# Making the first half's maxima between the matmuls of the last projection stage

## The chip, the cores and the metric

The kernel runs on one core of one Trainium2 chip. The metric is the time of the whole program on the device, in microseconds (us). Before the change it is 3143.72 us, the median of three runs (3142.24 to 3146.02).

## The reference

A block of cross attention and a gated feed-forward, all in float32, for 8 batches of 1024 rows of 512 columns, with 16 heads of 32:

```python
q = split_heads(layernorm(x) @ Wq.T); k = split_heads(ctx @ Wk.T); v = split_heads(ctx @ Wv.T)
scores = where(mask, einsum('bhqd,bhkd->bhqk', q, k) / sqrt(32), -inf)
x = x + merge_heads(softmax(scores) @ v) @ Wo.T
y = layernorm(x); y_prev = y shifted by one row (zeros first)
r = sigmoid((mu_r * y + (1 - mu_r) * y_prev) @ W_r)
k = square(relu((mu_k * y + (1 - mu_k) * y_prev) @ W_k))
out = x + r * (k @ W_v)
```

## The kernel before

Three programs run one behind the other, each in a block of its own; between two blocks all engines meet at a barrier.

**Projections (`project`).** There are 16 stages, n = 0 to 15, one for each batch i and half j of 512 rows. A stage turns c (TensorE transposes into the two banks `t_bank`; ScalarE copies the high part, VectorE subtracts for the low part), then makes 4 blocks of Q, 4 of K and 4 of V. A block is 12 matmuls of 128x512 (`products`, L36: three products of high and low halves for each of 4 chunks) into one of six banks `p_bank`. Q and K leave a bank as two halves, high by ScalarE (L277) and low by VectorE (L341), V by a VectorE copy (L353). The wait for `bank_free` ahead of a block asks for the bank of six blocks earlier. Between these blocks TensorE turns the x of the next stage; the last stage has none. SP stores Q and K (L143, two DMAs of 1 MB each), and V (L147, four of 256 KB) when the stage's blocks are out. GpSimd raises the variance of each stage to -0.5.

**Attention (`attend`).** A group is four heads of one batch: 32 groups, each in two halves of 512 queries, so NH = 64 halves. For a group, SP loads the high and low rows of Q and K one above the other into `q_stack` and `k_stack` (six DMAs of 256 KB, and for each of four heads three of 128 KB and one of the mask row), so that one matmul over 97 rows gives the scores. Two more rows of `q_stack` hold the negative maximum of each query as high and low part, against rows of ones in `k_stack`; over 99 rows a matmul gives scores less their maximum, and ScalarE takes Exp of them (L672).

The maxima of half t are made ahead in 32 tiles: TensorE computes a 128x512 tile of scores (L601), and VectorE reduces it to 128 maxima (L686). When all are there VectorE combines them (L698), TensorE turns them (L605), VectorE splits them into two halves (L691, L693), and SP sends them as two DMAs into `q_stack` (L487, `set_maxima`). The written order `fills` lists these tiles and turns; the turn of half t stands behind the fifth tile of half t + 1. Before the change the first 38 entries (32 tiles of half 0, five of half 1, the turn of half 0) run alone, at L610. Then half n has 32 units; a unit is one score matmul (L562), followed by the fills that `fills_at` gives to it: 42 in half 0, and about 33 in the others. Four times in a half TensorE gathers the weighted values (16 matmuls, L574), and once the sums (L586).

SP's program of the attention begins with eight small DMAs that copy ones into the stacks (L529, L530; GpSimd writes the ones first, L630), then loads group 0, V of group 0, group 1, V of group 1 and two weights of the third program, then waits for the maxima of half 0, and then goes through the halves. At the start of half n it sends loads of a later group, stores results and calls `set_maxima(n + 1)`. Every DMA is issued by SP and all share one hardware queue.

**Feed-forward (`finish`)** is the third program, unchanged.

Of the kernel before, what the change touches and what calls it, by code (L numbers as in the profile page):

```python
# [6 lines left out]
F32 = mybir.dt.float32  # L7
# [6 lines left out]
P = 128  # L14
# [15 lines left out]
def products(nc, out, stat, mov):  # L30
# [29 lines left out]
def project(nc, x, ctx_in, weights, mask, ident, identity_made, q_half, k_half, v_rows, mask_rows):  # L60
# [5 lines left out]
    with ExitStack() as ctx:  # L66
# [6 lines left out]
        nat = [sb(f"nat{k}", [P, C, D]) for k in range(3)]  # L73
# [9 lines left out]
        v_out = sb("v_out", [P, TT, D])  # L83
        stats = sb("stats", [P, TT, 6])
# [32 lines left out]
        v_stored = sem("v_stored")  # L117
        block = ctx.enter_context(nc.Block())

# [9 lines left out]
        def _(sp):  # L129
# [8 lines left out]
            def store(i, j):  # L138
# [26 lines left out]
            with sp.Fori(0, B - 1) as i:  # L165
                for j in range(NB):
# [4 lines left out]
                    store(i, j)  # L171
            for j in range(NB):
                store(B - 1, j)
# [3 lines left out]
            sp.wait_ge(mask_stored, 16 * G)  # L177

        @block.tensor
        def _(pe):  # L180
# [27 lines left out]

            def stage(i, j, ahead, begin=False):
                n = NB * i + j  # L210

                turn_c(i, j, range(2))
                for k, first, src in ((0, 0, xT), (1, C, cT)):
                    pe.wait_ge(t_free, weight_turns(1) + C + 2 if begin and k == 1 else turns(i, j, first) + (2 + C))
                    for o in range(C):
                        pe.wait_ge(bank_free, n * PB + (first + o + 1))
                        products(nc, p_bank[(first + o) % 6][:], lambda s, c: w[k][s][:, c, o * P:(o + 1) * P],
                                 lambda s, c: src[s][:, c, :]).then_inc(projected, 1)
# [8 lines left out]
                for tt in range(TT):  # L227
                    pe.wait_ge(bank_free, n * PB + (2 * C + tt + 1))
                    products(nc, p_bank[(2 * C + tt) % 6][:], lambda s, c: cT[s][:, c, tt * P:(tt + 1) * P],
                             lambda s, c: w[2][s][:, c, :]).then_inc(projected, 1)  # L230
# [12 lines left out]
            stage(B - 1, 1, None)  # L243

        @block.gpsimd
        def _(pool):
# [3 lines left out]
            with pool.Fori(0, NB * B) as n:  # L250
# [44 lines left out]
        def _(dve):  # L295
# [58 lines left out]

            moments_of(0, 0)
# [11 lines left out]
            stage(B - 1, 1, None)  # L367

def attend(nc, q_half, k_half, v_rows, mask_rows, inverse_rows, ident, attended, weights, nat, loaded):
# [7 lines left out]
    with ExitStack() as ctx:  # L377
# [7 lines left out]
        NH = NB * NG  # L385
        COLS = HG * TT
        TILES = COLS * NB
        RING = 3
        MRING = 4
        LAG = 5  # L390
        AHEAD = 14
# [11 lines left out]
        q_stack = [sb(f"q_stack{p}", [STACK + 2, NB, HG, BLK], F32R) for p in range(2)]  # L403
        k_stack = [sb(f"k_stack{p}", [STACK + 2, HG, L], F32R) for p in range(2)]
# [3 lines left out]
        part_max = [sb(f"part_max{p}", [P, COLS, NB]) for p in range(2)]  # L408
        neg_max = sb("neg_max", [P, COLS])
        max_half = [sb(f"max_half{s}", [COLS, P], F32R) for s in range(2)]  # L410
# [8 lines left out]
        ones_made = sem("ones_made")  # L419
# [29 lines left out]
        fills = []  # L449
        for t in range(NH):  # L450
            fills += [("tile", t, k) for k in range(LAG)] + ([("turn", t - 1, 0)] if t else [])
            fills += [("tile", t, k) for k in range(LAG, TILES)]
        fills.append(("turn", NH - 1, 0))
        last_tile = [fills.index(("tile", t, TILES - 1)) for t in range(NH)]
        turned = [fills.index(("turn", t, 0)) for t in range(NH)]

        begin = [turned[0] + 1]
        begin += [min(turned[n] + 1 + AHEAD - LAG, len(fills)) for n in range(1, NH)] + [len(fills)]

# [5 lines left out]
        def _(sp):  # L465
            def load_q(g, j):
                p = g % 2
                for row, s in enumerate((0, 0, 1)):
                    sp.dma_start(q_stack[p][row * DH:(row + 1) * DH, j, :, :].bitcast(F32),
                                 q_half[s][g, :, j * BLK:(j + 1) * BLK].rearrange("(h d) t -> d h t", h=HG)  # L470
                                 ).then_inc(q_loaded[p][j], 16)

            def load_k(g, h):
                p = g % 2
                for row, s in enumerate((0, 1, 0)):
                    sp.dma_start(k_stack[p][row * DH:(row + 1) * DH, h, :].bitcast(F32),
                                 k_half[s][g, h * DH:(h + 1) * DH, :]).then_inc(k_loaded[p][h], 16)
                sp.dma_start(k_stack[p][STACK - 1:STACK, h, :].bitcast(F32), mask_rows[g].rearrange("(a k) -> a k", a=1)
                             ).then_inc(k_loaded[p][h], 16)
# [4 lines left out]
            def set_maxima(t):  # L484
                sp.wait_ge(m_free, turned[t] + 1)
# [40 lines left out]
            sp.wait_ge(ones_made, 1)  # L526
            for p in range(2):
                for j in range(NB):
                    sp.dma_start(q_stack[p][STACK - 1:STACK, j, :, :].bitcast(F32), prob[j][0:1, :, :]).then_inc(ones_set, 16)  # L529
                    sp.dma_start(k_stack[p][STACK:STACK + 2, :, j * BLK:(j + 1) * BLK].bitcast(F32), prob[j][0:2, :, :]  # L530
                                 ).then_inc(ones_set, 16)
            load_q(0, 0)
            for h in range(HG):
                load_k(0, h)
            load_q(0, 1)
            load_v(0)
# [663 lines left out]
```

## Time and profile before

| | us |
|---|---|
| median of three runs | 3143.72 |
| the profiled execution | 3143.51 |
| its span | 3141.7 |
| TensorE matmuls busy | 3039.7 |
| VectorE busy | 2167.1 |
| GpSimd busy | 1772.7 |
| ScalarE busy | 1553.1 |

The span runs from the first to the last instruction that the profiler records; the rest of the execution lies around it. The projections fill it up to 606 us, the attention up to 2352, the feed-forward the rest. PE is TensorE's matmuls and PEld its weight loads, DVE is VectorE, ACT ScalarE, POOL GpSimd, SPq the queue from which SP issues DMAs. L12 is line 12 of the kernel before. A matmul's duration includes its way through the array, so consecutive ones overlap; their distance is read from their starts. The granted clock of TensorE is given as a share of 2.4 GHz.

### The profile page before, as it was taken

To read this page: it belongs to the slowest core of one execution; us is meant where nothing else is said; L and a number is where in the kernel's file an instruction comes from. 1 tells how busy PE (TensorE), PEld (TensorE's weight loads), DVE (VectorE), ACT (ScalarE), POOL (GpSimd) and SP (SyncE) were. 2 spreads that over 40 slices of the span, in tenths; PEclk is the share of its full clock that TensorE was granted. 3 is DMA by queue.
4 is the path that set the end of the run, shared out by engine and by line. 5 is a ranking of instruction groups with operands and counts; after the bars stand their busy time and mean duration, and the time that the engine had idled before them with its cause. 6 is when DMAs were issued, how large, how long until landed. Compare 5 with 4: busy or idle time off the path is not lost. (4 is left out here: it accounts for less than half of the span.)

```text
span 3141.7 us, 46798 instructions
## 1 busy us (share of the span) xinstructions
PE 3039.7 (97%) x16048; PEld 2007.1 (64%) x16048; DVE 2167.1 (69%) x3801; ACT 1553.1 (49%) x2894; POOL 1772.7 (56%) x1353
## 2 busy tenths in 40 slices
PE   8999999789999999999999999999986999999998
PEld 6888888545555555555555555555535888888887
DVE  5444455277777777777777777777726777777875
ACT  3222222136666666666666666666653433433442
POOL 0000000049999999999999999999971222222120
PEclk9999999879999999999999999999987999999999
DMA  6655555443232323232323232323203233233221
GB/s 216 214 192 209 190 207 177 153 118 96 69 96 69 96 69 96 69 96 69 96 69 96 69 96 70 96 70 96 59 25 108 67 107 107 64 96 107 91 69 54
DMA packets 209970, 331.20 MB, mean 105 GB/s; under 512 B 40064, under 2 KB 74952, under 8 KB 209800
## 3 DMA queue, kind: packets, MB, share of 16 engines
q1 hardware_dynamic: 209800, 329.06, 34.6%
q8 instruction: 91, 1.49, 0.2%
q14 instruction: 79, 0.65, 0.1%
HBM read 209.20 MB, written 118.10 MB: 104 GB/s over the span
## 5 line engine op out<-in xcount | busy, mean ns | idle before, releaser
L686 DVE TENSOR_REDUCE b_part_max<-b_m 128x1 f32<-128x512 f32 x2048 | 1259.4, 678 | 408.6 <-PE b_m L601 408.6
L643 POOL TENSOR_TENSOR b_acc<-b_acc,b_prob 128x512 f32<-128x512 f32 x1024 | 1276.3, 1301 | 0.0
L672 ACT ACTIVATE b_prob<-b_score 128x512 f32<-128x512 f32 x2048 | 1039.0, 623 | 301.7 <-PE b_score L562 191.3
L562 PE MATMUL b_score<-b_q_stack,b_k_stack 99*128 99x512 f32 x2048 | 843.7, 417 | 14.5 <-DMA b_q_stack<-b_max_half 13.4
L601 PE MATMUL b_m<-b_k_stack,b_q_stack 97*128 97x512 f32 x2048 | 817.0, 408 | 23.5 <-DMA b_k_stack<-mask_rows 23.2
L562 PEld LDWEIGHTS b_score<-b_q_stack,b_k_stack 99*128 99x128 f32 x2048 | 385.9, 189 | 370.4 <-issue 211.2
L574 PE MATMUL b_out<-b_prob,b_v_in 128*32 128x512 f32 x4096 | 494.9, 601 | 1.0 <-ACT b_prob L672 1.0
L601 PEld LDWEIGHTS b_m<-b_k_stack,b_q_stack 97*128 97x128 f32 x2048 | 393.4, 192 | 114.8 <-DVE b_part_max L686 44.4
L643 POOL TENSOR_TENSOR b_acc<-b_prob 128x512 f32<-128x512 f32 x256 | 320.6, 1288 | 133.2 <-ACT b_prob L672 133.2
L252 POOL TENSOR_TENSOR a_rstd<-a_variance,a_power 128x4 f32<-128x4 f32 x16 | 16.2, 1012 | 527.6 <-DVE a_variance L312 527.6
L574 PEld LDWEIGHTS b_out<-b_prob,b_v_in 128*32 128x32 f32 x4096 | 107.1, 109 | 238.8 <-issue 176.5
L871 POOL TENSOR_TENSOR c_a_half<-c_a_in,c_a_half 128x2048 fp32r<-128x2048 f32 x15 | 73.3, 4886 | 251.2 <-ACT c_a_half L962 251.2
L36 PE MATMUL c_v<-c_w,c_a_half 128*128 128x512 f32 x768 | 180.1, 393 | 10.0 <-issue 10.0
L36 PE MATMUL c_a<-c_xk,c_w 128*128 128x512 f32 x768 | 180.8, 395 | 7.7 <-DVE c_xk L1090 5.7
L36 PE MATMUL a_p<-a_xT,a_w 128*128 128x512 f32 x768 | 184.8, 396 | 0.0
L36 PE MATMUL a_p<-a_w,a_cT 128*128 128x512 f32 x768 | 182.7, 394 | 0.0
L36 PE MATMUL c_v<-c_w,c_kact 128*128 128x512 f32 x768 | 178.5, 391 | 0.0
L875 POOL TENSOR_TENSOR c_rstd<-c_variance,c_power 128x4 f32<-128x4 f32 x16 | 16.2, 1010 | 286.0 <-DVE c_variance L1065 286.0
L36 PE MATMUL a_p<-a_cT,a_w 128*128 128x512 f32 x768 | 177.3, 389 | 0.0
L36 PE MATMUL c_a<-c_w,c_xr 128*128 128x512 f32 x768 | 176.7, 389 | 0.0
L36 PEld LDWEIGHTS c_a<-c_xk,c_w 128*128 128x128 f32 x768 | 146.6, 191 | 39.4 <-issue 6.1
L36 PEld LDWEIGHTS c_v<-c_w,c_a_half 128*128 128x128 f32 x768 | 145.5, 190 | 40.5 <-issue 10.2
(92 smaller groups left out, 2805.2 us busy)
## 6 DMA issues: line engine op xcount, KB each, us to landing
b_q_stack<-q_half SPq DMA_DIRECT2D x192, 256.0 KB, 4.5
b_k_stack<-k_half SPq DMA_DIRECT2D x384, 128.0 KB
q_half<-a_q_out SPq DMA_DIRECT2D x32, 1024.0 KB, 5.4
k_half<-a_k_out SPq DMA_DIRECT2D x32, 1024.0 KB, 5.8
a_x_in<-in_x_dram SPq DMA_DIRECT2D x16, 1024.0 KB, 7.7
a_c_in<-in_ctx_dram SPq DMA_DIRECT2D x16, 1024.0 KB, 5.5
v_rows<-a_v_out SPq DMA_DIRECT2D x64, 256.0 KB, 3.0
b_v_in<-v_rows SPq DMA_DIRECT2D x32, 512.0 KB, 6.8
```

Source lines behind the costliest of these rows:

```text
L36: last = nc.tensor.matmul(out, stat(s, c), mov(m, c), start=n == 0, stop=n == 3 * C - 1)
L252: nc.gpsimd.tensor_tensor(rstd[:], variance[:], power[:], ALU.pow).then_inc(rstd_made, 1)
L562: nc.tensor.matmul(score[place(n, u) % RING][:], k_stack[p][:, h, kc * P:(kc + 1) * P], q_stack[p][:, n % 2, h, :], start=True, stop=True) ...
L574: last = nc.tensor.matmul(out_bank[h * DH:(h + 1) * DH, :], v_in[p][:, kc, h * DH:(h + 1) * DH], prob[kc][:, h, :], tile_position=(0, h * DH),
L601: last = nc.tensor.matmul(bank[:], q_stack[p][0:STACK, t % 2, h, qt * P:(qt + 1) * P], k_stack[p][0:STACK, h, j * BLK:(j + 1) * BLK], star ...
L643: nc.gpsimd.tensor_tensor(total[:, h, :], prob[0][:, h, :] if kc == 1 else total[:, h, :], prob[kc][:, h, :], ALU.add).then_inc(pool_added, 1)
L672: nc.scalar.activation(prob[kc][:, h, :], score[place(n, u) % RING][:], ACT.Exp).then_inc(read_out, 1)
L686: nc.vector.tensor_reduce(part_max[t % 2][:, col, j:j + 1], bank[:], mybir.AxisListType.X, ALU.max).then_inc(m_free, 1)
L871: nc.gpsimd.tensor_tensor(a_half[1][:], a_in[:], a_half[0][:].bitcast(F32), ALU.subtract).then_inc(a_low, 1)
L875: nc.gpsimd.tensor_tensor(rstd[:], variance[:], power[:], ALU.pow).then_inc(rstd_made, 1)
```

## The change

`fills` and the places in it are now made by one function that both programs call. The first 47 of its entries are made in the projections' block and the attention begins with entry 47. The first group's stacks, the partial maxima and their halves are allocated outside both programs. The two weights' buffers of the third program serve as the natural weights of the projections, `v_out` as the third.

```diff
+def maxima_order():
...
+    begin = [min(turned[n] + 1 + AHEAD - LAG, len(fills)) for n in range(NH)] + [len(fills)]
+    return fills, last_tile, turned, begin
 def products(nc, out, stat, mov, between=None):
...
+            if between and n % 4 == 0 and n < 3 * C:
+                between(n // 4 - 1)
@@ project @@
+        FIRST = begin[0]
+        IN_STAGE = turned_at[0] + 1
+        SLOTS = (PB - 1) * 3
+        def fills_in(f, slot):
+            at = (f - 1) * 3 + slot
+            return range(at * IN_STAGE // SLOTS, (at + 1) * IN_STAGE // SLOTS) if f else range(0)
@@ project, SP: behind the loop over batches 0 to 6 @@
+            sp.wait_ge(q_stored, 32 * (NB * (B - 1) + 1))
+            sp.wait_ge(k_stored, 32 * (NB * (B - 1) + 1))
+            sp.wait_ge(mask_stored, 16 * G)
+            sp.wait_ge(ones_made, 2)
             for j in range(NB):
-                store(B - 1, j)
+                load_queries(sp, q_first, q_group, 0, j, q_loaded)
+            for h in range(HG):
+                load_keys(sp, k_first, k_group, mask_rows, 0, h, k_loaded)
+            store(B - 1, 0)
+            store(B - 1, 1, set_maxima=True)
+            sp.wait_ge(max_set, 32)
@@ project, SP: in store(), between the stores of K and of V @@
+                if set_maxima:
+                    sp.wait_ge(m_free, turned_at[0] + 1)
+                    for s in range(2):
+                        sp.dma_start(q_first[STACK + s:STACK + s + 1, 0, :, :].bitcast(F32), max_half[s][:].bitcast(F32)
+                                     ).then_inc(max_set, 16)
@@ project, TensorE @@
+            def fill(e):
+                kind, t, k = fills[e]
+                bank = t_bank[e % 2]
+                if e == 0:
+                    pe.wait_ge(q_loaded, 48 * NB)
+                    pe.wait_ge(k_loaded, 64 * HG)
+                if e < 2:
+                    pe.wait_ge(t_free, turns(B - 1, NB - 1, C) + (C + 2))
+                else:
+                    pe.wait_ge(m_free, e - 1)
...
+                def fill_third(f, slot):
+                    if not ahead:
+                        for e in fills_in(f, slot):
+                            fill(e)
...
+                        fill_third(first + o, 2)
...
             stage(B - 1, 1, None)
+            for e in range(IN_STAGE, FIRST):
+                fill(e)
@@ project, GpSimd: ahead of the last two rstd @@
+            nc.gpsimd.memset(q_first[STACK - 1:STACK + 2, :, :, :].bitcast(F32), 1.0).then_inc(ones_made, 1)
+            nc.gpsimd.memset(k_first[STACK - 1:STACK + 2, :, :].bitcast(F32), 1.0).then_inc(ones_made, 1)
@@ project, VectorE @@
+            def last_stage(n):
+                split_low(B - 1, NB - 1, C, cT)
+                for f in range(PB + 1):
+                    if f < PB:
+                        for e in fills_in(f, 0):
+                            take(e)
...
+                    if f < PB:
+                        for slot in range(1, 3):
+                            for e in fills_in(f, slot):
+                                take(e)
+                for e in range(IN_STAGE, FIRST):
+                    take(e)
@@ attend, SP @@
             load_v(0)
+            sp.dma_start(q_stack[1][STACK - 1:STACK, :, :, :].bitcast(F32), q_stack[0][STACK - 1:STACK, :, :, :].bitcast(F32)
+                         ).then_inc(ones_set, 16)
+            sp.dma_start(k_stack[1][STACK:STACK + 2, :, :].bitcast(F32), k_stack[0][STACK:STACK + 2, :, :].bitcast(F32)
+                         ).then_inc(ones_set, 16)
             load_q(1, 0)
...
             load_weights(sp, weights, nat, loaded)
-            set_maxima(0)
@@ attend, TensorE @@
+                if u == 0 and n > 0:
+                    pe.wait_ge(max_set, n * 32)
...
+                    if k == 0 and t == 2:
+                        pe.wait_ge(ones_set, 32)
...
-            pe.wait_ge(ones_set, 128)
-            for e in range(begin[0]):
-                fill(e)
```

`begin[0]` was 38 (the turn of half 0 and all before it) and is now 47: nine more tiles of half 1 are made ahead of the attention. Of the 47, 38 stand in the last projection stage, in slots behind each fourth matmul of blocks 1 to 11; 28 slots hold one and five hold two; one of the five is the last slot, behind the last product, with a tile and the turn. VectorE takes them in the same order in `last_stage`, which evicts block f - 1 between the first and the second slot of block f. The nine others follow behind the stage, still in the projections' block. Group 0 is loaded behind the V store of stage 13.

## Rows read from the trace of the kernel before

**Rows 1.** The page: busy time, share of the span and instructions of each engine.

```profile
PE 3039.7 (97%) x16048; PEld 2007.1 (64%) x16048; DVE 2167.1 (69%) x3801; ACT 1553.1 (49%) x2894; POOL 1772.7 (56%) x1353
```

**Rows 2.** Busy us in three stretches (from:to, length), clock, DMA share, GB/s.

```profile
571.00:606.00 35.00, 34.91 (x162) 28.71 (x161) 10.83 (x17) 6.85 (x12) 0.00 (x0) 1.00 0.43 150
...
629.00:653.00 24.00, 21.75 (x38) 10.72 (x38) 22.77 (x40) 0.00 (x0) 0.00 (x0) 0.50 1.05 242
...
667.00:688.00 21.00, 20.69 (x105) 10.86 (x105) 18.70 (x34) 13.26 (x24) 21.00 (x18) 1.00 0.01 2
```

**Rows 3.** Order of time, last stage and seam: start us, us, engine, line, operation.

```profile
575.70 8.45 PE L36 MATMUL a_p<-a_xT,a_w 128*128 128x512 f32 x36
...
576.18 1.29 DVE L324 TENSOR_TENSOR a_cT<-a_t,a_cT 128x512 fp32r<-128x512 f32 x2 [2.33 <-ACT a_cT L263]
...
583.99 11.04 PE L36 MATMUL a_p<-a_cT,a_w 128*128 128x512 f32 x48
...
594.87 11.04 PE L36 MATMUL a_p<-a_w,a_cT 128*128 128x512 f32 x48
...
605.95 0.69 DVE L353 COPY a_v_out<-a_p 128x512 f32<-128x512 f32 x1 [2.03 <-PE a_p L36]
606.67 2.29 SPq L147 DMA_DIRECT2D v_rows<-a_v_out  x4
612.28 3.54 POOL L630 MEMSET b_prob<- 2x2048 f32 x2 [66.90 <-POOLq L66]
615.77 0.12 POOL L632 MEMSET b_ones_block<- 128x32 f32 x1
```

**Rows 4.** Order of time, the loads and the first tiles.

```profile
621.39 1.35 SPq L469 DMA_DIRECT2D b_q_stack<-q_half  x3
622.79 1.36 SPq L476 DMA_DIRECT2D b_k_stack<-k_half  x3
...
629.12 21.47 PE L601 MATMUL b_m<-b_k_stack,b_q_stack 97*128 97x512 f32 x37 [23.21 <-DMA b_k_stack<-mask_rows]
...
629.93 19.82 DVE L686 TENSOR_REDUCE b_part_max<-b_m 128x1 f32<-128x512 f32 x33 [23.29 <-PE b_m L601]
...
652.76 1.18 SPq L487 DMA_DIRECT2D b_q_stack<-b_max_half  x2
```

**Rows 5.** Order of time, TensorE at the starts of halves 0 and 1.

```profile
660.58 0.79 PE L562 MATMUL b_score<-b_q_stack,b_k_stack 99*128 99x512 f32 x1 [9.70 <-DMA b_q_stack<-b_max_half]
...
666.71 0.72 PE L601 MATMUL b_m<-b_k_stack,b_q_stack 97*128 97x512 f32 x2
...
688.77 0.40 PE L562 MATMUL b_score<-b_q_stack,b_k_stack 99*128 99x512 f32 x1
```

**Rows 6.** Order of time, SP and GpSimd in stages 13 and 14.

```profile
508.10 1.01 POOL L252 TENSOR_TENSOR a_rstd<-a_variance,a_power 128x4 f32<-128x4 f32 x1 [35.26 <-DVE a_variance L312]
...
535.93 2.30 SPq L147 DMA_DIRECT2D v_rows<-a_v_out  x4
549.26 0.93 SPq L143 DMA_DIRECT2D q_half<-a_q_out  x2
```

**Rows 7.** Order of time, TensorE in a later half.

```profile
720.02 0.40 PE L601 MATMUL b_m<-b_k_stack,b_q_stack 97*128 97x512 f32 x1
...
722.83 0.40 PE L601 MATMUL b_m<-b_k_stack,b_q_stack 97*128 97x512 f32 x1
723.16 1.92 PE L574 MATMUL b_out<-b_prob,b_v_in 128*32 128x512 f32 x16
725.01 0.50 PE L562 MATMUL b_score<-b_q_stack,b_k_stack 99*128 99x512 f32 x1
...
734.90 0.40 PE L562 MATMUL b_score<-b_q_stack,b_k_stack 99*128 99x512 f32 x1
...
735.49 0.40 PE L601 MATMUL b_m<-b_k_stack,b_q_stack 97*128 97x512 f32 x1
```

**Rows 8.** The DMAs that carry the maxima (L487, 128 of them), all halves.

```profile
DMA to landing us min/median/max: 1.8/1.8/7.2
```

More of the change, by code:

```diff
@@ L27, with tile_of_scores, load_queries, load_keys @@
 MASKED = float(2.0 ** 120)
-def products(nc, out, stat, mov):
+NH = NB * NG
+COLS = HG * TT
+TILES = COLS * NB
+LAG = 5
+AHEAD = 14
+def maxima_order():
+    fills = []
+    for t in range(NH):
+        fills += [("tile", t, k) for k in range(LAG)] + ([("turn", t - 1, 0)] if t else [])
+        fills += [("tile", t, k) for k in range(LAG, TILES)]
+    fills.append(("turn", NH - 1, 0))
+    last_tile = [fills.index(("tile", t, TILES - 1)) for t in range(NH)]
+    turned = [fills.index(("turn", t, 0)) for t in range(NH)]
+    begin = [min(turned[n] + 1 + AHEAD - LAG, len(fills)) for n in range(NH)] + [len(fills)]
+    return fills, last_tile, turned, begin
+def tile_of_scores(nc, bank, q_stack, k_stack, t, k):
+    h, qt, j = k // (TT * NB), k // NB % TT, k % NB
+    return nc.tensor.matmul(bank[:], q_stack[0:STACK, t % 2, h, qt * P:(qt + 1) * P],
+                            k_stack[0:STACK, h, j * BLK:(j + 1) * BLK], start=True, stop=True)
+def load_queries(sp, stack, q_group, g, j, loaded):
+    for row, s in enumerate((0, 0, 1)):
+        sp.dma_start(stack[row * DH:(row + 1) * DH, j, :, :].bitcast(F32),
+                     q_group[s][g, :, j * BLK:(j + 1) * BLK].rearrange("(h d) t -> d h t", h=HG)).then_inc(loaded, 16)
+def load_keys(sp, stack, k_group, mask_rows, g, h, loaded):
+    for row, s in enumerate((0, 1, 0)):
+        sp.dma_start(stack[row * DH:(row + 1) * DH, h, :].bitcast(F32),
+                     k_group[s][g, h * DH:(h + 1) * DH, :]).then_inc(loaded, 16)
+    sp.dma_start(stack[STACK - 1:STACK, h, :].bitcast(F32), mask_rows[g].rearrange("(a k) -> a k", a=1)
+                 ).then_inc(loaded, 16)
+def products(nc, out, stat, mov, between=None):
     n = 0
@@ L83, in project @@
         v_out = sb("v_out", [P, TT, D])
+        nat = spare + [v_out]
         stats = sb("stats", [P, TT, 6])
@@ L446, in sums_place, with made @@
             return place(n + 1, BEFORE_SUMS) - 1 if n + 1 < NH else place(n, U - 1) + 1
[L449 to L458, printed above, removed]
+        fills, last_tile, turned, begin = maxima_order()
+        FIRST = begin[0]
+        def made(e):
+            return e + 1 - FIRST
         def fills_at(n, u):
@@ L484, in set_maxima @@
             def set_maxima(t):
-                sp.wait_ge(m_free, turned[t] + 1)
+                sp.wait_ge(m_free, made(turned[t]))
                 for s in range(2):
@@ L628, in _ @@
         def _(pool):
-            for j in range(NB):
-                ones = nc.gpsimd.memset(prob[j][0:2, :, :], 1.0)
-            ones.then_inc(ones_made, 1)
             nc.gpsimd.memset(ones_block[:], 1.0).then_inc(block_made, 1)
@@ L682, in take @@
                 bank = m_bank[e % MRING]
-                dve.wait_ge(m_filled, e + 1)
+                dve.wait_ge(m_filled, made(e))
                 if kind == "tile":
@@ L705, in invert @@
                 nc.vector.reciprocal(inverse[:], sums_in[:]).then_inc(inverse_made, 1)
-            for e in range(len(fills)):
+            for e in range(FIRST, len(fills)):
                 take(e)
@@ L1180 @@
+        finish(nc, x, attended.ap().rearrange("(b g) p t -> b g p t", g=G),
+               inverse_rows.ap().rearrange("(b g j) h t -> b j h g t", g=G, j=NB), (mu_r, mu_k), later, ident, nat, loaded, out)
 _INS = ['x', 'ctx_1024', 'mask_Bx1x1xS2_bf1', 'L0_xattn_Wq', 'L0_xattn_Wk', 'L0_xattn_Wv', 'L0_xattn_Wo',
```

166 lines of the change are left out of this document (94 added, 72 removed).

## The prediction, made before the change was run

> **What bounds the kernel now.** I read first the engines' shares (TensorE has matmuls on the way for 97% of the span [rows 1]), then the stretches around the seam between projections and attention [rows 2]. They say where TensorE is not the limit: in the last projection stage it is busy 34.91 of 35 us at full clock; from 629 to 653 it runs the first 37 tiles of scores at the lower clock (0.50, which is 1.2 GHz) and VectorE is busy 22.77 of 24 us; from 667 to 688 both are busy and the clock is 1.00 (2.4 GHz). The order of time fills in the rest [rows 3 to 5]. The last product ends at 594.87 + 11.04 = 605.91. The V store is issued until 608.96, lands, and a barrier lets GpSimd go at 612.28. Ones are written and loads issued; the first tile of scores starts at 629.12, VectorE takes one tile per 19.82/33 = 0.60 us, the maxima are sent at 652.76, and the first score matmul of the attention starts at 660.58, after 9.70 us of waiting for them. From 605.91 to 660.58, 54.7 us, no projection and no attention advances. Behind 660.58 TensorE sets the time nearly everywhere, so whatever the seam loses the span loses.
>
> **The change, part by part.** I call T0 the start of the first score matmul (660.58 before) and H1 the start of the second half (688.77 before [rows 5]); what follows H1 is the same code with the same full buffers, and I let it move as a block.
>
> *Loads of the first group.* SP issues them right behind the V store of stage 13, whose issue ends at 538.23; the next store (Q of stage 14) is issued at 549.26 [rows 6]. They are 22 DMAs, issued at 1.36/3 = 0.45 us each at most [rows 4]: 10.0 us in a gap of 11.0. The bytes are 6 x 256 KB + 12 x 128 KB + 4 x 4 KB = 3.16 MB, at the 242 GB/s of [rows 2] 13.1 us, so landed by about 555 even with the Q store behind them; the first tile wants them at 576.6. The stores behind get later by a few us; their buffers are next written a stage (36 us) later. Cost nothing; if the cover went, each us late is a us on TensorE.
>
> *Ones by GpSimd.* Two memsets of 3 partitions x 4096 elements. Two of 2 x 2048 took 3.54 us [rows 3]: 1.77 each, twice the length 3.5 each, 7 us in all. GpSimd idles 35.26 us ahead of a rstd there [rows 6]. Nothing. The third natural weight shares v_out, which is not written until its products are done: nothing.
>
> *38 fills in the last stage (37 tiles, one transpose).* One each four products, none in the first group of twelve; 36 stand ahead of the last product, two behind. A product costs (594.87 - 583.99)/48 = 0.2267 us [rows 3]. A tile between other fp32r matmuls costs (722.83 - 720.02)/12 = 0.234 [rows 7]. 36 x 0.234 = 8.4 us. Below, they can't be cheaper; above, the nearest row is a transpose set between two such matmuls, 735.49 - 734.90 = 0.59 for two steps, so 0.36 for it, where a step is 0.234. I take 0.234, since 97 and 99 rows alternate at that price in the same data type, and keep 0.36 + for the range.
>
> *The two transpose banks.* The first tile needs all four split copies of cT taken: VectorE ends them at 576.18 + 1.29 = 577.47; TensorE gets there at 575.70 + 4 x 0.227 = 576.61. It waits 0.9 us, and queued behind it are all products. From then on a slot is 4 x 0.2267 + 0.234 = 1.14 us. VectorE has per three slots 3 x 0.60 + 0.69 (one eviction, [rows 3]) = 2.5 us for 3.4 us of TensorE; the four double slots add one 0.60 each. A bank is asked for again two fills later, 2.3 us, and comes back in about 0.44 (pipeline, as 629.12 to 629.93 less half at full clock) + 0.60, with an eviction ahead 1.8 at most. No wait. Ends: 0 and 2 us for all of them.
>
> So the last product ends at 605.91 + 8.4 + 0.9 = 615.2.
>
> *Behind the last product.* VectorE takes tile 36, the cast and subtraction of the turned maxima (0.60 + 0.3 + 0.3), then the last V copy: SP can issue the two maxima DMAs (1.18 [rows 4]) about 1.6 us after the last product and the V store 1.2 later, ending at +5.0 where it ended at +3.05. Landing and barrier as before (608.96 to 612.28), the memset of the ones block and TensorE's start 0.3: T0 = 615.2 + 5.0 + 3.3 + 0.3 = 623.8. The nine remaining tiles run on VectorE from +2.2 to +7.6, beside the landing (+8.3), so they cost nothing; if they were 1 us slower they would. The maxima fly beside the V store; in an empty queue they take 1.8 us [rows 8]. T0 comes 660.58 - 623.8 = 36.8 us earlier.
>
> *The first half.* It keeps 33 of 42 fills. TensorE's own time: 6.13 us for the first seven units at the lower clock [rows 5], then 25 units and 26 fills, 51 x 0.234 = 11.9, three gathers at (725.01 - 722.83) - 0.234 = 1.95, the turn 0.36: 24.2 us, against 28.2 before, which VectorE's 42 x 0.60 held. So a 4.0 us gain is on offer.
>
> *What is late next.* The maxima of the second half are turned about 19 us behind T0 and their DMAs are issued behind everything that SP has sent. What is sent behind the barrier is the V rows, the second group and two weights. In the trace of before, from the first load's issue at 621.39 to the landing of the maxima that let TensorE go at 660.58 the queue was never empty (DMA share 1.05 [rows 2]): 39.2 us, the 7.2 us landing being the longest of 128 with a median of 1.8 [rows 8]. Take away the 3.16 MB that are loaded earlier now: 39.2 - 13.1 = 26.1 us from the first issue, which is now 0.2 ahead of T0. The maxima of half 1 land 25.9 us behind T0, TensorE wants them at 24.2: a new wait of 1.7 us. Ends: 0 (they overtake the weights) and 3.5. The V rows go first and the second group's keys land some 10 to 11 us behind T0 (7.7 us from first issue to first tile before, 1.5 for ones and 2.2 for the V rows ahead), wanted at about 13: no wait, 2 us if I am wrong.
>
> H1 = 623.8 + 25.9 = 649.7, 39.1 us earlier. The profiled execution took 3143.51 us (span 3141.7): 3104.4, and the median of the runs is 0.2 above that: 3104.6.
>
> **A rule against the change.** In the profile, tiles between score matmuls over four banks ran at granted clock 1.00, while tiles alone, paced by VectorE, stayed at 0.50 [rows 2]. The Trainium skill, "TensorE: Matmul & The Clock Gate", section "A second HAM failure mode: psum-queue depth-cycling", warns that a TensorE which cycles through PSUM banks and pauses briefly between groups may swing between its two clocks. Here the interleaved rows don't show that, but no row has two banks and pauses. By the row the stage costs 8.4 us more, by the rule up to the sum of the last rival below.
>
> **Rivals.**
> A. The maxima don't queue behind the weights, or the clock is still high at T0 because the nine tiles keep TensorE half awake. For: the gap without matmuls is some 1.5 us instead of 55. Against: lone tiles did not raise the clock. Without the queue H1 comes 1.7 us earlier: 3102.9; with the high clock too, 6.13 us shrink to 3.4: 3100.2.
> B. Each fill costs TensorE more, by a change of shape between 128 and 97 rows or by short bank waits. For: fill to gather is 723.16 - 722.83 = 0.33, 0.1 more than a step. Against: that is another data type and tile position. 36 x 0.2 = 7 us: 3112.
> C. The loads are not there at the first tile, so the early start does not do what it says. SP would have to slip behind the Q store and the transfers share the queue with 3 MB of stores: 5 to 15 us, 3110 to 3120. Against: 20 us of slack.
> D. Slower: the two banks hold TensorE at each fill, it pauses 36 times and the granted clock falls to 1.2 GHz for the last stage. The products go from 0.227 to 0.44 ((666.71 - 660.58)/14 = 0.44 per matmul at that clock), 144 x 0.21 + 36 x 0.20 = 37 us, and with holds of more than 0.06 us per fill the 39 us are gone: 3142 to 3151. Against: VectorE has 0.9 us to spare per three slots.
>
> **How the numbers follow.** Forecast 0.60, A 0.18, B 0.12, C 0.05, D 0.03, rest 0.02. The forecast's own range is 3102 to 3108 (fills 0 to 2, wait 0 to 3.5, barrier 0.5). With A's ends and most of B below 3111, 3100 to 3111 leaves out about 2 in 10. What a measurement of this kernel tells from no change is 0.2%, 6 us: all but D is faster by more. Faster 0.97, same 0.01, slower 0.02.
>
> **What would show it.** In the changed profile: the last product's end near 615 and 36 tiles at 1.1 us distances in the last stage; one wait of 0.9 us at the first; clock 1.00 there; first score matmul near 624; VectorE's tiles of the first half no longer back to back; a wait of 1 to 3 us of TensorE for the maxima at the second half's start near 650, their landing long again; the halves behind it with the same 26.1 us. Wrong it would be by a wait for loads ahead of the first tile, products spaced wider than 0.227 us behind a tile, a clock of 0.50 before 615, or a T0 set by VectorE's nine tiles and not by the V store.

## The result, and the profile after

The changed kernel takes 3109.51 us (median of 4 runs, 3108.81 to 3110.23), the kernel before beside it 3144.03 us (3142.24 to 3146.02): ratio 0.9891, 95% interval 0.9876 to 0.9906, 34.5 us faster. The forecast was 3104.6: right in sign, inside 3100 to 3111, and outside the likeliest case's own range of 3102 to 3108. The profiled execution took 3108.81 us where the working said 3104.4, with a span of 3107.0 where it was 3141.7. So the span is 34.7 us shorter, and 4.4 us are to be explained.

The page, engines' busy time of the changed kernel:

```profile
PE 3028.2 (97%) x16048; PEld 2002.1 (64%) x16048; DVE 2172.3 (70%) x3801; ACT 1551.8 (50%) x2894; POOL 1775.8 (57%) x1353
```

Against [rows 1] the instructions are the same in number, and TensorE is busy 11.5 us less: most of the gain is idle time that went. The stretches of the changed kernel (from:to, length, then busy us of TensorE, its weight loads, VectorE, ScalarE, GpSimd, granted clock, DMA share, GB/s), the last stage first, then the seam, the first half, and the wait in front of the second half:

```profile
580.00:600.00 20.00, 20.00 (x88) 16.32 (x87) 16.34 (x26) 2.99 (x5) 0.00 (x0) 1.00 0.29 106
...
616.00:625.00 9.00, 6.63 (x12) 3.30 (x13) 6.65 (x11) 0.88 (x2) 0.13 (x1) 0.62 0.53 157
...
623.00:624.00 1.00, 0.96 (x2) 0.83 (x3) 0.00 (x0) 0.13 (x1) 0.00 (x0) 0.50 0.17 33
...
632.00:640.00 8.00, 8.00 (x49) 4.44 (x42) 6.12 (x12) 4.60 (x10) 8.00 (x7) 1.00 1.06 230
...
644.00:646.00 2.00, 2.00 (x14) 1.23 (x7) 1.12 (x3) 0.91 (x2) 2.00 (x3) 1.00 1.05 388
...
648.00:649.00 1.00, 0.00 (x0) 0.00 (x0) 0.40 (x1) 0.00 (x0) 1.00 (x1) 0.91 0.98 245
...
650.00:656.00 6.00, 5.37 (x20) 3.00 (x24) 2.77 (x4) 2.39 (x4) 2.79 (x3) 0.53 0.19 46
```

The last stage, which in [rows 2] left VectorE idle for 24 of 35 us, now has it busy 16.34 of 20 with TensorE full and the clock at 1.00 (2.4 GHz). The first half begins at the lower clock (0.50 from 623 to 624) and runs at 1.00 from its thirteenth matmul on, at 628.3. At 648 TensorE does nothing, with the queue at 0.98; behind that the clock is 0.53 for six microseconds.

The order of time of the changed kernel (start, us, engine, line, operation, idle before it and what ended that):

```profile
537.52 2.87 SPq L62 DMA_DIRECT2D q_first<-q_half  x6
...
547.74 2.19 SPq L208 DMA_DIRECT2D q_half<-a_q_out  x2
...
576.06 0.47 PE L56 MATMUL a_t<-k_first,q_first 97*128 97x512 f32 x1 [0.74 <-DVE a_cT L438]
577.28 0.39 PE L56 MATMUL a_t<-k_first,q_first 97*128 97x512 f32 x1
578.42 0.39 PE L56 MATMUL a_t<-k_first,q_first 97*128 97x512 f32 x1
...
612.91 1.07 PE L79 MATMUL a_p<-a_w,a_cT 128*128 128x512 f32 x4
...
615.47 1.25 SPq L213 DMA_DIRECT2D q_first<-max_half  x2
616.76 2.51 SPq L217 DMA_DIRECT2D v_rows<-a_v_out  x4
...
622.85 0.13 POOL L753 MEMSET b_ones_block<- 128x32 f32 x1 [78.96 <-POOLq L114]
...
623.04 0.79 PE L689 MATMUL b_score<-q_first,k_first 99*128 99x512 f32 x1 [1.20 <-POOL b_ones_block L753]
...
642.08 1.18 SPq L621 DMA_DIRECT2D q_first<-max_half  x2
650.63 0.80 PE L689 MATMUL b_score<-q_first,k_first 99*128 99x512 f32 x1 [3.71 <-DMA q_first<-max_half]
656.96 0.60 ACT L773 ACTIVATE b_raw<-b_out 128x512 f32<-128x512 f32 x1 [2.34 <-PE b_out L701]
```

The loads of the first group are issued in the gap of stage 14, and the Q store behind them starts at its old distance. The first tile waits 0.74 us for the split copies, the next ones stand 1.14 us apart. The last product ends at 612.91 + 1.07 = 613.98, the first score matmul (T0) is at 623.04, the second half starts (H1) at 650.63 after 3.71 us of waiting for the maxima, which landed 7.9 us behind their issue.

Where the 4.4 us are, against the forecast: H1 came 0.9 us late. From H1 to ScalarE's first raw copy it took 656.96 - 650.63 = 6.33 us, where it took 4.48 before: +1.85, with the low clock behind the wait. From there to the last half's first unit, 1618 us, it moved as a block to 0.3 us. From that unit to the feed-forward's first transpose, 42.43 us for 40.29: +2.1. Behind that -0.9. Sum 4.4.

### The profile page after: what moved, and what is told of

The parts are those of the page before. It is cut to its first block and busy times, and to the rows that moved or that the text cites. A ratio compares the mean times of both kernels' runs of the same rounds, so it can differ in the third digit from the quotient of the medians.

```text
span 3107.0 us, 46779 instructions
## 1 busy us (share of the span) xinstructions
PE 3028.2 (97%) x16048; PEld 2002.1 (64%) x16048; DVE 2172.3 (70%) x3801; ACT 1551.8 (50%) x2894; POOL 1775.8 (57%) x1353
## 5 line engine op out<-in xcount | busy, mean ns | idle before, releaser
L805 DVE TENSOR_REDUCE part_max<-b_m 128x1 f32<-128x512 f32 x2002 | 1232.6, 679 | 384.1 <-PE b_m L56 384.0
L689 PE MATMUL b_score<-q_first,k_first 99*128 99x512 f32 x1024 | 422.3, 417 | 4.9 <-DMA q_first<-max_half 3.7
L689 PE MATMUL b_score<-b_q_stack,b_k_stack 99*128 99x512 f32 x1024 | 421.8, 418 | 4.8 <-DMA b_q_stack<-max_half 3.8
L56 PE MATMUL b_m<-b_k_stack,b_q_stack 97*128 97x512 f32 x1024 | 405.0, 401 | 0.0
L56 PE MATMUL b_m<-k_first,q_first 97*128 97x512 f32 x978 | 388.2, 402 | 0.0
L689 PEld LDWEIGHTS b_score<-b_q_stack,b_k_stack 99*128 99x128 f32 x1024 | 192.5, 189 | 186.7 <-issue 105.1
L689 PEld LDWEIGHTS b_score<-q_first,k_first 99*128 99x128 f32 x1024 | 194.2, 190 | 181.1 <-issue 106.5
L56 PEld LDWEIGHTS b_m<-b_k_stack,b_q_stack 97*128 97x128 f32 x1024 | 194.7, 190 | 39.3 <-DVE part_max L805 15.3
L56 PEld LDWEIGHTS b_m<-k_first,q_first 97*128 97x128 f32 x978 | 186.4, 191 | 38.7 <-DVE part_max L805 15.4
```

What stands on the lines that cost most here:

```text
L56: return nc.tensor.matmul(bank[:], q_stack[0:STACK, t % 2, h, qt * P:(qt + 1) * P], k_stack[0:STACK, h, j * BLK:(j + 1) * BLK], start=True ...
L689: nc.tensor.matmul(score[place(n, u) % RING][:], k_stack[p][0:STACK + 2, h, kc * P:(kc + 1) * P], q_stack[p][0:STACK + 2, n % 2, h, :], st ...
L805: nc.vector.tensor_reduce(part_max[t % 2][:, col, j:j + 1], bank[:], mybir.AxisListType.X, ALU.max).then_inc(m_free, 1)
```

## The experiments

The landmarks of every profile follow (us), to which the text refers. "Raw 0" is ScalarE's first copy of the attention's output, "last unit" the first score matmul of the last half, "ffn" the first transpose of the feed-forward's weights, "stretch" the time between these two.

| kernel | T0 | raw 0 | last unit | ffn | stretch | span |
|---|---|---|---|---|---|---|
| before | 660.58 | 693.25 | 2311.63 | 2351.92 | 40.29 | 3141.7 |
| changed | 623.04 | 656.96 | 2275.66 | 2318.09 | 42.43 | 3107.0 |
| weights behind half 2 | 623.29 | 651.49 | 2270.38 | 2310.85 | 40.47 | 3100.9 |
| one weight ahead | 623.33 | 651.48 | 2270.39 | 2310.84 | 40.45 | 3100.9 |
| no tail tiles | 623.34 | 656.03 | 2274.95 | 2316.55 | 41.60 | 3105.6 |
| not interleaved | 641.80 | 674.13 | 2293.12 | 2333.61 | 40.49 | 3123.7 |
| same, six banks | 635.09 | 669.14 | 2287.96 | 2328.43 | 40.47 | 3118.4 |
| short seam | 620.69 | 649.18 | 2267.92 | 2310.73 | 42.81 | 3099.9 |
| before, weights behind half 2 | 654.90 | 687.20 | 2305.92 | 2347.89 | 41.97 | 3136.3 |
| short seam, +0.9 | 622.07 | 651.52 | 2270.02 | 2310.32 | 40.30 | 3100.0 |
| short seam, +1.8 | 621.28 | 650.53 | 2269.74 | 2313.55 | 43.81 | 3102.7 |
| short seam again | 621.59 | 650.30 | 2268.66 | 2310.82 | 42.16 | 3097.6 |
| weights behind half 2 again | 621.71 | 649.58 | 2268.27 | 2308.68 | 40.41 | 3098.5 |

**The maxima and the weights.** The theory is that the wait at H1 is the queue of natural weights ahead of the maxima.

```diff
-            load_weights(sp, weights, nat, loaded)
             for n in range(NH):
                 half(n)
+                if n == 2:
+                    load_weights(sp, weights, nat, loaded)
```

> The changed kernel, but the two weights of the feed-forward (2 x 1 MB) are sent behind the third half's work on SP and no longer ahead of the first half. Theory Q (the wait of 3.71 us at the second half's start is the maxima queued behind the weights): that wait falls to 0.5 us at most, the clock does not fall to 0.50 there, H1 comes from 650.6 to about 646.9 and the low-clock stretch of 650 to 656 (about 1.8 us lost between H1 and the first raw copy) goes as well: 5 us faster than the changed kernel, about 3104.5. Rival L (the maxima's DMAs are slow in themselves, or their turn is late): the wait stays near 3.7 us, time 3109.5.

Measured 3100.78 us (3100.39 to 3102.75), ratio 0.9861 (0.9846 to 0.9876). The order of time:

```profile
623.29 0.79 PE L690 MATMUL b_score<-q_first,k_first 99*128 99x512 f32 x1 [1.20 <-POOL b_ones_block L754]
...
642.68 1.18 SPq L621 DMA_DIRECT2D q_first<-max_half  x2
...
651.49 0.60 ACT L774 ACTIVATE b_raw<-b_out 128x512 f32<-128x512 f32 x1 [1.55 <-PE b_out L702]
```

The maxima are issued at the same distance from T0 (19.4 us for 19.0) and land 1.8 us later, and no wait for them stands at H1. From T0 to raw 0 it takes 28.20 us for 33.92: 3.5 us less up to H1 (24.07 for 27.59), and 2.2 us less behind it (4.13 for 6.33), where the clock no longer falls. The weights in the queue are the cause. By medians the gain is 8.7 us. By the profiled executions it is 6.1: raw 0 is 5.5 us earlier, the stretch at the end 2.0 us shorter (below), and what lies behind it 1.1 us longer. The other 2.6 us are how far the two profiled executions lie from their medians, the changed kernel's 0.7 below and this one's 2.0 above.

One of the two weights ahead, the other behind half 2:

```diff
-            load_weights(sp, weights, nat, loaded)
+            load_weights(sp, weights[:1], nat[:1], loaded[:1])
...
+                if n == 2:
+                    load_weights(sp, weights[1:], nat[1:], loaded[1:])
```

> As the run before, but only the second weight is moved; one (1.05 MB) stays ahead of the first half. At the 380 GB/s that the weights moved at, 1.05 MB are 2.8 us. Theory Q: the wait at H1 is 3.7 - 2.8 = about 1 us, short enough that the clock stays up: about 3106 or a little below. Rival L: 3109.5 and 3.7 us.

Measured 3103.20 us (3102.68 to 3105.41), 0.9872 (0.9857 to 0.9887). The wait is gone altogether, more than expected: the one weight keeps the queue full until 644.5, and the maxima, issued at 642.67, land at most 3.7 us later, ahead of H1 at 647.35. The profile is that of the kernel above in every landmark; why its median is 2.4 us higher stays open (the profiled executions took 3102.68 and 3102.75).

The same edit in the kernel before:

> The kernel before the change with the two weights sent behind the third half, as in the run with the weights late. Before the change the first half's maxima landed 7.2 us after issue, behind the weights, and TensorE waited 9.70 us for them. Theory Q (the same queue): they land in 1.8 to 2.5 us, T0 from 660.6 to about 655.3, 5 us faster than before: about 3139. Then 5 of the 43 us between the kernel before and the changed one with the weights late have nothing to do with where the tiles are made. Rival L: no difference, 3144.

Measured 3139.36 us (3138.03 to 3141.03, 11 runs), 0.9981 (0.9972 to 0.9990), 6.2 us less than the kernel before beside it (3145.59). T0 is at 654.90, where 655.3 was expected:

```profile
654.90 0.80 PE L563 MATMUL b_score<-b_q_stack,b_k_stack 99*128 99x512 f32 x1 [4.35 <-DMA b_q_stack<-b_max_half]
```

The wait of 9.70 us [rows 5] is 4.35. From the last product's end to T0 it takes 49.2 us for 54.7. So 5.5 us of the seam of before were these weights alone, and the changed kernel did not remove that cost: it moved it from T0 to H1.

**What the nine tail tiles are worth.** The tiles behind the last product are taken back into the first half.

```diff
-    begin = [...] + [len(fills)]
+    begin = [turned[0] + 1]
+    begin += [min(turned[n] + 1 + AHEAD - LAG, len(fills)) for n in range(1, NH)] + [len(fills)]
```

> The changed kernel with entry 38 as the attention's first, so that the nine tiles behind the last projection stage are made in the first half again (42 fills there). My account: T0 is set by the V store (stays 623.0, within 0.3), the first half is then held by VectorE, 42 x 0.60 + gaps = 28.2 us as before the change, H1 at 651.2 without a wait for maxima and so with the clock at 1.00: 3108 to 3110, no difference. Rival (VectorE's nine tiles, which end at 622.56, set T0): T0 earlier by 1 to 2 us.

Measured 3108.03 us (3106.96 to 3109.26), 0.9886 (0.9871 to 0.9901), as expected. Order of time:

```profile
623.34 0.80 PE L690 MATMUL b_score<-q_first,k_first 99*128 99x512 f32 x1 [8.41 <-POOL b_ones_block L754]
...
656.03 0.60 ACT L774 ACTIVATE b_raw<-b_out 128x512 f32<-128x512 f32 x1 [1.66 <-PE b_out L702]
```

T0 doesn't move and TensorE stands 8.41 us for the barrier: the tail tiles lie beside the landing, as predicted. Without them the first half has 42 tiles again and is as long as before (32.69 us from T0 to raw 0 for 32.67), and H1, at 651.55, is only 0.9 us later than where the changed kernel's wait puts it. The 4 us that the tail offers the first half are lost to the wait.

**Interleaving against an early start alone.** The loads stay early, but all of the first half's tiles come behind the last product. The two DMAs of the maxima go behind the V store, since their wait would hold it up.

```diff
-            return range(at * IN_STAGE // SLOTS, (at + 1) * IN_STAGE // SLOTS) if f else range(0)
+            return range(0)
...
-            for e in range(IN_STAGE, FIRST):
+            for e in range(FIRST):
                 fill(e)
...
-                for e in range(IN_STAGE, FIRST):
+                for e in range(FIRST):
                     take(e)
```

> One part alone: the first group is loaded during the projections as in the changed kernel, but all 47 entries of the order are made behind the last product (still in the projections' block, two banks), V store ahead of the maxima's DMAs. TensorE's last product at 604.4, then VectorE paces: 47 x 0.60 = 28.2 us, 0.7 of V copy, 0.6 of turn, barrier 0.6 and start 0.3: T0 about 634.8, 11.8 us later than with interleaving, and the same 27.6 us to H1: about 3121. So of the 34.5 us gained 23 come from the loads and the ones off the seam, 12 from the interleaving. Rival: if TensorE lost more than 9.3 us in the interleaved stage by switching, the difference would be smaller than 11.

Measured 3128.16 us (3124.86 to 3129.84), 0.9949 (0.9935 to 0.9962), worse than expected. VectorE's tiles, and the stretch they are in:

```profile
604.91 25.36 DVE L474 TENSOR_REDUCE part_max<-a_t 128x1 f32<-128x512 f32 x33
...
612.00:620.00 8.00, 7.84 (x11) 2.88 (x10) 6.97 (x11) 0.00 (x0) 0.00 (x0) 0.50 0.00 0
```

A tile costs 25.36/33 = 0.77 us, not the 0.60 of [rows 4]: with two banks at clock 0.50 TensorE and VectorE wait for each other. Whether that is the banks was tested next, with six of them:

```diff
-                bank = t_bank[e % 2]
+                bank = p_bank[e % 6]
...
-                if e < 2:
-                    pe.wait_ge(t_free, ...)
+                if e < 6:
+                    pe.wait_ge(bank_free, NB * B * PB + 6)
                 else:
-                    pe.wait_ge(m_free, e - 1)
+                    pe.wait_ge(m_free, e - 5)
```

> As the run that is not interleaved, but the 47 entries behind the last product go over the six banks of the projections, which are free by then, and not over the two of the transposes. In that run VectorE took 25.36/33 = 0.77 us per tile over two banks at the lower clock, while before the change it took 0.60 over four banks at the same clock. Theory B (two banks are too few once TensorE needs 0.43 us and a hand-over for a tile): back to 0.60 us, T0 from 641.8 to 641.8 - 46 x 0.17 = about 634, 8 us faster: about 3120. Rival S (VectorE or the stack's place in memory is slower there, not the banks): 0.77 us per tile and 3128 as before.

Measured 3120.55 us (3118.45 to 3122.65), 0.9921 (0.9906 to 0.9936).

```profile
606.43 19.82 DVE L474 TENSOR_REDUCE part_max<-a_p 128x1 f32<-128x512 f32 x33 [0.65 <-PE a_p L56]
```

19.82/33 = 0.60 us: it was the two banks and the hand-over that goes with them. The two kernels split the gain of 37.5 us at T0: 18.8 us come with the early loads and the removed barrier gap (660.58 to 641.80), and would be 25.5 with enough banks; interleaving brings the other 18.7, or 12.

**A shorter seam.** With the weights behind half 2, the V store goes ahead of the maxima's DMAs, the tail is six tiles over the product banks, and VectorE takes the last slot's tile behind the last V copy.

```diff
+                sp.wait_ge(bank_free, n * PB + (6 + PB))
+                for g in range(G):
+                    sp.dma_start(v_rows[...], v_out[...]).then_inc(v_stored, 16)
                 if set_maxima:
...
-                sp.wait_ge(bank_free, n * PB + (6 + PB))
-                for g in range(G):
-                    sp.dma_start(v_rows[...], v_out[...]).then_inc(v_stored, 16)
...
-                bank = t_bank[e % 2]
+                bank = t_bank[e % 2] if e < IN_STAGE else p_bank[e - IN_STAGE]
```

> The run with the weights late, and a shorter seam: the last V copy and the V store go ahead of the last tile, the turn and the maxima's DMAs, and of the nine tiles behind the stage six stay, each in a free bank of its own. Theory V (T0 is set by the last V copy, the V store, its landing and the barrier): the V copy starts 1.4 us earlier and the store no longer stands behind 1.25 us of maxima's issue, so T0 comes from 8.9 to 6.7 us behind the last product, about 621.1. The first half keeps 36 fills, 0.7 us more of TensorE: 1.5 us faster than with the weights late alone, about 3099. Rival T (VectorE's tiles or the maxima's landing end last): T0 stays at 623 and nothing is gained, 3100 to 3102.

Measured 3101.78 us (3100.43 to 3102.36), 0.9860 (0.9845 to 0.9875). Its seam:

```profile
613.86 0.69 DVE L506 COPY a_v_out<-a_p 128x512 f32<-128x512 f32 x1 [0.16 <-PE a_p L80]
614.58 2.30 SPq L213 DMA_DIRECT2D v_rows<-a_v_out  x4
...
620.69 0.80 PE L696 MATMUL b_score<-q_first,k_first 99*128 99x512 f32 x1 [4.42 <-POOL b_ones_block L760]
```

Counted from the end of the last product, which the profiles place differently (613.82 here, 614.43 with the weights alone late), the V store is issued at +0.76 us for +2.79, and T0 comes at +6.87 for +8.86: both 2.0 us earlier. Of the seam's 9 us, what stands ahead of the V store is on the path one for one. The last unit is still 2.5 us earlier, and the time was expected near 3099, but the feed-forward starts at 2310.73, where it did at 2310.85. The gain went in the stretch between.

**The stretch at the end of the attention.** The last score sums (sixteen matmuls with the ones block) of the kernel before, the changed one, the one with the weights behind half 2, and the short seam, one fence each:

```profile
2342.71 1.06 PE L586 MATMUL b_score<-b_acc,b_ones_block 128*32 128x512 f32 x8 [0.68 <-POOL b_acc L643]
2343.59 1.90 PE L586 MATMUL b_score<-b_prob,b_ones_block 128*32 128x512 f32 x16
```

```profile
2307.12 1.43 PE L713 MATMUL b_score<-b_acc,b_ones_block 128*32 128x512 f32 x8 [2.36 <-POOL b_acc L764]
2308.31 3.29 PE L713 MATMUL b_score<-b_prob,b_ones_block 128*32 128x512 f32 x16
```

```profile
2301.59 1.06 PE L714 MATMUL b_score<-b_acc,b_ones_block 128*32 128x512 f32 x8 [0.66 <-POOL b_acc L765]
2302.47 1.90 PE L714 MATMUL b_score<-b_prob,b_ones_block 128*32 128x512 f32 x16
```

```profile
2299.76 1.10 PE L720 MATMUL b_score<-b_acc,b_ones_block 128*32 128x512 f32 x8 [2.37 <-POOL b_acc L771]
2300.64 3.60 PE L720 MATMUL b_score<-b_prob,b_ones_block 128*32 128x512 f32 x16
```

In the second and fourth TensorE waits 2.4 us for GpSimd's sum where the others wait 0.7, and the sixteen matmuls take 3.3 to 3.6 us for 1.90: one and the same code, data and buffers. The theory was that this end depends on where the granted clock falls, and so on when it comes, not on the edit. Two kernels delay the short seam by a longer or shorter memset ahead of the ones block, and two repeat the best pair.

```diff
+            nc.gpsimd.memset(acc[1][0:2, 0:2, :], 1.0).then_inc(block_made, 1)
+            pool.wait_ge(block_made, 1)
             nc.gpsimd.memset(ones_block[:], 1.0).then_inc(block_made, 1)
```

> The short seam with one more GpSimd memset of 2 x 1024 ahead of the ones block, for which TensorE waits: T0 0.9 us later (1.77 us for 2048 elements before the change). Theory P (where the granted clock falls in the last half depends on when that half runs, and this moves the end by up to 2.5 us): from the last half's first score matmul to the feed-forward's first transpose the trace shows 40.3 to 42.8 us over six kernels, 42.8 in the short seam, with its last sums at the lower clock (3.60 us for 16 matmuls, 1.90 at the other). Shifted by 0.9 us the stretch changes by something else than 0, so the time changes by -1.5 to +0.9. Rival R (the stretch follows from the kernel's order alone): it stays 42.8 and the time grows by 0.9.

Measured 3101.97 us (3100.81 to 3102.24), 0.9857 (0.9840 to 0.9873), stretch 40.30. The stretch is short, but the time is 1.8 us above the short seam beside it (3100.15, below), where -1.5 to +0.9 was expected: a miss. With twice the length (0:4):

> As the run before with a memset of 2 x 2048, T0 1.8 us later, so near where the run with the weights late alone has it (40.5 us for that stretch). Theory P: the stretch falls to 40.3 to 41.5 and the whole is no slower than the short seam without delay, 0 to -0.7 us. Rival R: 1.8 us slower.

Measured 3103.28 us (3103.15 to 3104.46), 0.9862 (0.9846 to 0.9878), stretch 43.81, where no more than 41.5 was expected, and 3.1 us above the short seam, where 1.8 was the most: a miss of both theories. The same kernel as the short seam, and the same as the weights behind half 2, once more:

> The short seam once more, beside the kernels of this call: the reference for the two delayed ones. Theory P and rival R alike: last stretch 42.8 us, and 41 to 44 us faster than the kernel before.

Measured 3100.15 us (3099.34 to 3103.41), 0.9855 (0.9839 to 0.9872), stretch 42.16. It is 46.1 us below the kernel before beside it (3146.29), where 41 to 44 was expected.

> The run with the weights late once more, on the same chip as the short seam. By T0 alone the short seam should be 2.5 us faster than this one; theory P says that the last stretch gives that back (40.5 here, 42.8 there) and that the two are equal within 1 us.

Measured 3101.13 us (3100.27 to 3104.06), 0.9858 (0.9842 to 0.9874), stretch 40.41. The repeated kernels' T0 differ by 0.9 and 1.6 us from their first profiles, as much as the delays were meant to be. Behind the last product the delays are there as meant (T0 at +7.86 and +8.78 us for +6.87 and +6.93 without), but the last product itself ends anywhere from 612.50 to 614.66 in the nine profiles that share this last stage, so the two delays don't trace a curve. Behind T0 the low clock also lasted longer with them (6.6 and 6.1 us for 4.0 and 4.7), and T0 to raw 0 took 29.45 and 29.25 us for 28.49 and 28.71.

What the table does show: the stretch takes 40.3 to 43.8 us with no change in its own code, and its moment alone doesn't set it, since 40.30 and 43.81 belong to last units at 2270.02 and 2269.74. One thing goes with it in all thirteen profiles. The last half's first unit has waited 3.4 to 4.0 us for its maxima, and the clock is 0.50 to 0.52 for the four microseconds behind it. In the next four it is 0.97 to 1.00 in the seven profiles with a stretch of 40.3 to 40.5, and 0.65 to 0.91 in the six with a longer one. Those eight microseconds in the kernel before (stretch 40.29), and then in the one with +1.8 (43.81):

```profile
2311.63:2315.63 4.00, 4.00 (x16) 1.55 (x20) 0.25 (x1) 2.08 (x4) 0.36 (x1) 0.51 0.03 2
2315.63:2319.63 4.00, 3.68 (x19) 1.31 (x11) 0.00 (x0) 2.93 (x7) 1.70 (x2) 1.00 0.20 68
```

```profile
2269.74:2273.74 4.00, 4.00 (x14) 1.52 (x18) 0.25 (x1) 2.08 (x4) 0.00 (x0) 0.50 0.02 2
2273.74:2277.74 4.00, 3.70 (x17) 1.24 (x9) 0.00 (x0) 1.94 (x4) 0.60 (x1) 0.71 0.12 46
```

In the long one the clock is low once more in the middle of the stretch:

```profile
2293.74:2297.74 4.00, 4.00 (x14) 1.30 (x17) 0.25 (x1) 3.58 (x8) 4.00 (x4) 0.85 0.03 2
2297.74:2301.74 4.00, 3.56 (x16) 0.93 (x8) 0.00 (x0) 1.30 (x3) 4.00 (x4) 0.73 0.00 0
```

So the length of the stretch goes with how soon the clock is back behind the wait; that is a correlation, no run set it on purpose, and what decides how soon stays open. The short seam and the late weights alone can't be told apart (3100.15 and 3101.13, run side by side): both are some 8 to 9 us faster than the changed kernel and 43 to 46 us faster than the kernel before beside them, and no version here is faster.

## Why the prediction was right, and where it missed

- *Loads and ones at no cost*: held. Issue from 537.52, the Q store at 547.74, no wait for them at the first tile.
- *The projections*: not predicted. The last stage's long run of products begins 1.5 us earlier than in [rows 3] (574.15 for 575.70). 0.5 us of it is there by 26 us, where of the change only the buffers of the natural weights are in use; the rest grows through the stages. The cause is open, and the same code ends its last product at 612.50 to 614.66 in nine profiles, so part of it may be chance. All later landmarks hold this 1.5 us, and the forecast's T0 is as near as it is by its help: without it T0 would be 624.5 for 623.8.
- *38 fills at 0.234, wait 0.9*: held. The wait was 0.74 us, the distance 1.14, the last product's end 613.98; 615.2 less 1.5 is 613.7.
- *The clock*: 1.00 in the last stage, at two banks with a pause at the first only. The stage cost what the row said. The rule of the Trainium skill ("TensorE: Matmul & The Clock Gate", section "A second HAM failure mode: psum-queue depth-cycling") that was weighed against the row is about a TensorE that pauses often between its groups; here it paused once, for 0.74 us, and then was busy 20.00 of 20 us, so the stage shows that two banks alone cost nothing and doesn't test the rule. Two banks did cost where tiles stood alone (0.77 for 0.60 us), but there by TensorE and VectorE waiting for each other at a granted clock that was low with six banks too (0.50 from 612 to 620 with two, 0.55 with six).
- *The seam, 8.6 us*: 9.06. The V store began at +2.78 us, as forecast, but its four issues took 2.51 us and not 2.29 (end at +5.3, not +5.0), and the landing with the barrier took 3.6, not 3.3. T0 623.04 for 623.8. The tail tiles were slower, 6.40/9 = 0.71 us each in the profile with the weights late, and still hidden.
- *First half 24.2 us of TensorE*: T0 to the start of the wait is 650.63 - 3.71 - 623.04 = 23.9. Held, though one reading was wrong on the way: before the change, 42 x 0.60 is 25.2 us and not the 28.2 that VectorE is said to have held, and VectorE was busy 18.70 of 21 us there [rows 2]. The offer of 4 us hangs on the 28.2 that was measured, not on that product.
- *Wait of 1.7 us for the maxima*: the mechanism was right, its size was not. The term that failed is "take away the 3.16 MB ...: 39.2 - 13.1 = 26.1 us": the queue's 39.2 us were not all bytes. From the first load's issue to the wait's end it took 650.63 - 622.86 = 27.8 us now (the first issue behind the barrier is at 622.86), 11.4 us less and not 13.1. The DMA share (last but one) of the changed kernel, and SP's next load:

```profile
646.00:646.50 0.50, 0.50 (x3) 0.40 (x3) 0.50 (x2) 0.50 (x2) 0.50 (x1) 1.00 1.03 375
646.50:647.00 0.50, 0.42 (x2) 0.00 (x0) 0.50 (x2) 0.50 (x2) 0.50 (x2) 1.00 0.50 160
648.00:650.00 2.00, 0.00 (x0) 0.00 (x0) 0.40 (x1) 0.00 (x0) 2.00 (x2) 0.71 1.01 239
...
646.48 1.28 SPq L62 DMA_DIRECT2D q_first<-q_half  x3
```

The same of the kernel before:

```profile
657.50:658.00 0.50, 0.00 (x0) 0.00 (x0) 0.00 (x0) 0.00 (x0) 0.00 (x0) 0.50 1.07 393
658.50:659.00 0.50, 0.00 (x0) 0.00 (x0) 0.00 (x0) 0.00 (x0) 0.00 (x0) 0.50 0.37 114
659.50:660.00 0.50, 0.00 (x0) 0.00 (x0) 0.00 (x0) 0.00 (x0) 0.00 (x0) 0.50 0.03 10
```

The queue ran full until about 646.5 now and until about 658.3 before, so the full part fell from 36.9 to 23.6 us, 13.3 us less: the price of the bytes was right. But "the queue was never empty" was not: before, TensorE started 2.3 us behind the end of the full part, in a queue that had run dry. Now it started 4.1 us behind it, and in those 4.1 us the queue filled again with loads that SP issued at 646.48, behind the maxima. That this is why the maxima landed later is likely and was not tested; the two kernels that are not interleaved have the same loads there, and 3.3 and 4.4 us. Of the 2.0 us over 1.7, 1.7 us (27.8 for 26.1) came from this term, and 0.3 us from TensorE being ready 23.9 us behind T0 and not 24.2.
- *"What follows H1 ... I let it move as a block"*: the main miss, 1.85 us at the start and 2.1 at the end, less 0.9. At the start it is shown: in a wait of 3.7 us the clock falls to 0.50, and the kernel without the wait has no such loss (H1 to raw 0 in 4.13 us for 6.33; against the 4.48 before the change it is 1.85, where TensorE waited a little for VectorE and its units stood 0.60 us apart for 0.47). At the end the cause is open. The sum had priced waiting as if TensorE came out of it at the clock it went in with.
- *Rivals*: A did not occur in the changed kernel: the maxima queued, and the clock at T0 was 0.50 in spite of the nine tail tiles. Its first half (no queue) is what moving the weights made true. H1 came at 647.36 where A's sum gives 648.0, and the profiled execution took 3102.75 us, near A's 3102.9; the median is 3100.78. B, C and D did not occur.

## What to carry to other kernels

When a bulk load and a small transfer that a matmul waits for share a queue, ask of every speed-up where the small one now stands: here the change turned a wait of 9.7 us into one of 3.7 us at the next place, and moving two loads behind it, one line, was worth another 8.7 us by medians, of which the traces place 5.7 there. Price a wait on TensorE by its length and by the low clock behind it, here 1.5 to 2.2 us for waits of 2.1 to 4.3. And work that is taken out of a seam must be spread over slots where both engines have room; the same tiles behind each other, over two banks, took back half of it.

## What the runs showed of the hardware

- Small DMAs behind two loads of 1 MB landed 7.9 us after issue, with the queue at share 1.05 and 388 GB/s; without the weights they landed in 1.8 us. The Trainium skill ("DMA: Bandwidth & Descriptors", section "Queues, rings and completion order") says that SP's queue has one ring on each of the 16 engines and that each engine takes its descriptors in ring order; the trace agrees.
- A 97-row tile set between groups of four 128-row products cost 0.23 us and nothing for the switch, 36 times.
- TensorE's clock fell to 0.50 with a wait of 3.71 us and was 0.53 for the next six; the units up to raw 0 took 6.33 us there and 4.13 without a wait. Waits of 2.12 and 4.32 us at the same place (the two kernels that are not interleaved) were followed by 5.59 and 5.97.
- Tiles of 128x512 whose maxima VectorE takes out of PSUM came every 0.60 us over four or six banks and every 0.77 over two, both at TensorE's lower clock (0.50 to 0.55).
- The same kernel's profiles differ by 0.9 to 1.6 us at T0, and the end of the attention by up to 3.5 us between kernels with the same code there. Differences of 2 us between two versions' landmarks were therefore not read as effects of an edit, unless they are distances within one profile.
